# The base of the second residual in a two-layer graph kernel, moved from VectorE to GpSimd

**Profiler page.** The page is one execution under the profiler, slowest core; times in us unless marked ns, Lnnn a source line. Parts: engine busy times, 40 slices in busy tenths (PEclk is TensorE's granted clock), DMA queues, the critical chain, the costliest instruction groups (busy, mean ns, idle before and its releaser), DMA issues.

```text
span 2409.8 us, 39582 instructions
## 1 busy us (share of the span) xinstructions
PE 2369.6 (98%) x11910; PEld 1378.7 (57%) x11910; DVE 1844.8 (77%) x5547; ACT 1048.6 (44%) x1946; POOL 12.1 (1%) x20
## 2 busy tenths in 40 slices
PE   6999999999999999999999999999999999999997
PEld 4555555555555555555555555555555555555553
DVE  6777777777777777777777777777777777777775
ACT  3444444444444444444444444444444444444443
POOL 2000000000000000000000000000000000000000
PEclk8999999999999999999999999999999999999999
DMA  5223323232322333232323323232332333232222
GB/s 186 64 75 82 82 72 82 75 83 72 85 76 78 79 78 83 72 85 74 80 76 81 82 72 83 74 83 72 85 80 75 80 76 83 72 85 77 77 55 55
DMA packets 328659, 191.92 MB, mean 80 GB/s; under 512 B 276720, under 2 KB 293120, under 8 KB 328640
## 3 DMA queue, kind: packets, MB, share of 16 engines
q1 hardware_dynamic: 328384, 190.90, 30.3%
q0 software_dynamic: 256, 0.79, 0.1%
HBM read 90.97 MB, written 33.55 MB: 52 GB/s over the span
## 4 chain that ended last, share of the span: by engine, by line
PE 96%; DVE 2%; ACT 1%; DMA 0%; issue 0%; SPq 0%; DVEq 0%; ACTq 0%
PE u_ps L481 9%; PE u_ps L482 9%; PE h_ps L343 9%; PE u_ps L487 9%; PE h_ps L349 9%; PE h_ps L344 9%; PE l_ps L349 5%; PE xw_ps L344 5%; PE xw_ps L343 5%; PE l_ps L343 5%; PE l_ps L344 5%; PE xw_ps L349 5%; PE l_ps L421 2%; PE gx_ps L358 1%; PE y_ps L504 1%; PE l_ps L427 1%
## 5 line engine op out<-in xcount | busy, mean ns | idle before, releaser
L481 PE MATMUL u_ps<-w_hi,zT_hi 128*128 128x512 f16 x1024 | 391.6, 382 | 4.4 <-DMA zT_lo<-z_lo 4.4
L343 PE MATMUL h_ps<-w_hi,gxT_hi 128*128 128x512 f16 x1024 | 391.2, 382 | 4.3 <-DVE w_lo L958 4.3
L482 PE MATMUL u_ps<-w_lo,zT_hi 128*128 128x512 f16 x1024 | 390.1, 381 | 0.0
L344 PE MATMUL h_ps<-w_lo,gxT_hi 128*128 128x512 f16 x1024 | 389.8, 381 | 0.0
L608 ACT ACTIVATE G_hi<-adj_ps 128x128 f16<-128x128 f32 x128 | 35.4, 277 | 648.3 <-PE y_ps L504 648.3
L888 DVE SCALAR_TENSOR_TENSOR h<-h_ps,dn,b_all 128x512 f32<-128x512 f32 x256 | 191.4, 748 | 79.7 <-PE h_ps L349 78.6
L349 PE MATMUL h_ps<-w_hi,gxT_lo 128*128 128x512 f16 x1024 | 241.9, 379 | 0.0
L487 PE MATMUL u_ps<-w_hi,zT_lo 128*128 128x512 f16 x1024 | 241.9, 379 | 0.0
L343 PE MATMUL xw_ps<-w_hi,xT_hi 128*128 128x512 f32 x512 | 226.5, 442 | 8.9 <-DVE w_lo L956 8.9
L343 PE MATMUL l_ps<-w_hi,xT_hi 128*128 128x512 f32 x512 | 226.3, 442 | 0.0
L768 DVE COPY dsum<-adj_ps 128x2 f32<-128x2 f32 x128 | 20.4, 159 | 252.4 <-ACT G_hi L608 252.4
(11 more groups left out here) (128 smaller groups left out, 4534.8 us busy)
## 6 DMA issues: line engine op xcount, KB each, us to landing
x_in<-in_x_pair SPq DMA_DIRECT2D x128, 512.0 KB, 3.5
out<-y_out SPq DMA_DIRECT2D x128, 256.0 KB, 2.3
adj_in<-in_adj_pair SPq DMA_DIRECT2D x128, 128.0 KB, 2.0
stage_a<-in_W0T SPq DMA_DIRECT2D x4, 512.0 KB, 6.8
stage_b<-in_W1T SPq DMA_DIRECT2D x4, 512.0 KB, 9.9
stage_a<-in_W2T SPq DMA_DIRECT2D x4, 512.0 KB, 5.3
zT_hi<-z_hi SPq DMA_TRANSPOSE x128, 3.3
zT_lo<-z_lo SPq DMA_TRANSPOSE x128, 3.2
```

The costliest lines, as they stand in the source:

```text
L343: nc.tensor.matmul(ps[:, :], hi[:, k * P:(k + 1) * P], w_hi[k], start=(first and k == 0), stop=False)
L344: nc.tensor.matmul(ps[:, :], hi[:, k * P:(k + 1) * P], w_lo[k], start=False, stop=False)
L481: nc.tensor.matmul(u_ps[:, :], zT_hi[:, p, k, :], w2_hi[:, k, :], start=(k == 0), stop=False)
L482: nc.tensor.matmul(u_ps[:, :], zT_hi[:, p, k, :], w2_lo[:, k, :], start=False, stop=False)
```

**Starting point.**

- median of 3 runs: 2412.13 us (2411.05 to 2412.55)
- profiled execution: its time / its span: 2411.67 us / 2409.8 us
- mean granted TensorE clock: 0.994
- busy: TensorE matmul / VectorE / ScalarE / GpSimd: 98% / 77% / 44% / 1%
- chain of waits that ended last: PE 96%, DVE 2%, ACT 1%
- VectorE, 1000 to 1600 us: L913 (bias_y) / L921 (base_y), mean of one: 733 / 691 ns
- VectorE, 1000 to 1600 us: L768 waiting for ScalarE (G_hi): 65.1 us in 32 waits
- start of L931 in two iterations that follow each other: 1201.10 and 1219.48 us

**Task.**

```python
h = jax.nn.relu(hypergraph_conv(x1, adj, W1, b1))
h = layer_norm(h, gamma, beta)
y = hypergraph_conv(h, adj, W2, b2)      # Dn * (H (Be * (H^T (h W2^T)))) + b2
y = y + x1                               # the layer's own residual
x = _layernorm(x1 + y)                   # so 2 * x1 enters the last norm
```

**Patch.** The two fused VectorE operations (scalar_tensor_tensor, L913 and L921) go. GpSimd's program gets a loop over all graphs in which it makes the same base of four operations: x1 + b2, dn2 * v, their sum, and x1 once more. The waits of VectorE are unchanged but for the two operations taken out, and `dve.wait_ge(st0_done, i + 1)` stands ahead of `node_bias_scale` now.

```diff
+            def base(g, p, q):
+                pool.wait_ge(dq_done, g + 1)
+                pool.wait_ge(x1_done, g + 1)
+                if later(g, 1):
+                    pool.wait_ge(bias_done, g)
+                if later(g, 2):
+                    pool.wait_ge(r1_done, g - 1)
+                nc.gpsimd.tensor_tensor(base_y[:, p, :], x1[:, p, :], b2_all[:, :], ALU.add).then_inc(half_done, 1)
+                nc.gpsimd.tensor_scalar_mul(bias_y[:, :], v_all[:, :], dn[:, q, 2:3]).then_inc(beta_done, 1)
+                pool.wait_ge(half_done, g + 1)
+                pool.wait_ge(beta_done, g + 1)
+                nc.gpsimd.tensor_tensor(base_y[:, p, :], base_y[:, p, :], bias_y[:, :], ALU.add).then_inc(bias_done, 1)
+                pool.wait_ge(bias_done, g + 1)
+                nc.gpsimd.tensor_tensor(base_y[:, p, :], base_y[:, p, :], x1[:, p, :], ALU.add).then_inc(base_done, 1)
+
+            pool.wait_ge(v_copied, 1)
+            pool.wait_ge(bias_loaded, 32)
+            for g in range(4):
+                base(g, g % 2, g)
+            with pool.Fori(4, GRAPHS, 4) as i:
+                for e in range(4):
+                    base(i + e if e else i, e % 2, e)
@@ VectorE's functions
-            def beta_part(g, p):
-                dve.wait_ge(dq_done, g + 1)
-                ...
-                nc.vector.scalar_tensor_tensor(out=bias_y[:, :], in0=v_all[:, :], scalar=dn[:, p, 2:3], in1=b2_all[:, :],
-                                               op0=ALU.mult, op1=ALU.add).then_inc(bias_done, 1)
-
-            def base(g, p):
-                ...
-                if later(g, 2):
-                    dve.wait_ge(r1_done, g - 1)
-                nc.vector.scalar_tensor_tensor(out=base_y[:, p, :], in0=x1[:, p, :], scalar=2.0, in1=bias_y[:, :],
-                                               op0=ALU.mult, op1=ALU.add).then_inc(base_done, 1)
@@ VectorE's iteration
-                if within(i - 2, GRAPHS):
-                    beta_part(i - 2, (e + 2) % 4)
@@
                     stats0(i)
+                    dve.wait_ge(st0_done, i + 1)
                     node_bias_scale(i, e)
-                    dve.wait_ge(st0_done, i + 1)
-                if within(i - 2, GRAPHS):
-                    base(i - 2, e % 2)
                 if within(i, GRAPHS):
                     aggregate0()
```

More of the change, by code:

```diff
@@ L212, in two_layer_graph_kernel @@
         u_ready, u_hi_done, u_lo_done = sem("u_ready"), sem("u_hi_done"), sem("u_lo_done")
-        bias_done, base_done = sem("bias_done"), sem("base_done")
+        half_done, beta_done, bias_done, base_done = (
+            sem("half_done"), sem("beta_done"), sem("bias_done"), sem("base_done"))
         y_ready, r1_done, st1_done, mv1_done, sd1_done, rs1_done, nb1_done, y_done = (
@@ L905, in shift_h @@
                                                op0=ALU.mult, op1=ALU.mult).then_inc(nbh_done, 1)
-            def beta_part(g, p):
-                dve.wait_ge(dq_done, g + 1)
[L909 to L912, removed]
-                nc.vector.scalar_tensor_tensor(out=bias_y[:, :], in0=v_all[:, :], scalar=dn[:, p, 2:3], in1=b2_all[:, :],
-                                               op0=ALU.mult, op1=ALU.add).then_inc(bias_done, 1)
-            def base(g, p):
-                dve.wait_ge(bias_done, g + 1)
-                dve.wait_ge(x1_done, g + 1)
-                if later(g, 2):
-                    dve.wait_ge(r1_done, g - 1)
-                nc.vector.scalar_tensor_tensor(out=base_y[:, p, :], in0=x1[:, p, :], scalar=2.0, in1=bias_y[:, :],
-                                               op0=ALU.mult, op1=ALU.add).then_inc(base_done, 1)
             def residual1(g, p):
```

**Predicted.** The prediction took TensorE, busy for 98% of the span, as the bound: 2412.1 + 0 in the loop + 2.2 in the drain + 0.4 at the start = 2414.7 us, range 2411 to 2422.

**Outcome.** New time over old: 1.0016, so close to no change.

| | before | after |
|---|---|---|
| median | 2411.74 us (2410.59 to 2412.94, 20 runs) | 2415.43 us (2413.64 to 2417.33, 20 runs) |
| ratio after / before | | 1.0016, 95% interval 1.0009 to 1.0023 |
| span of the profiled execution | 2409.8 us | 2415.5 us |
| busy: TensorE / VectorE / ScalarE / GpSimd | 98 / 77 / 44 / 1% | 98 / 77 / 43 / 29% |

The kernel became slower by 3.69 us, or 0.16%. The profiled execution of after took 2417.33 us, so its span lies above what the medians would give; its rows serve to find the place, the medians to size it.

The account below looks back on a forecast made before the run.

Parts of the forecast that it names:

- the start: Start of the kernel, before the loop: the change may lose 0.4 us there.
- the drain: Last graphs, where TensorE waits 4.4 us for transposes: shift_h and z_low delayed perhaps 1.2 and 1.0 us, 2.2 in sum.
- The loop: Repeating iterations of 18.38 us: TensorE bounds them and VectorE's changes stay off the path, so 0 us.
- the 1.42 us taken from VectorE: Two VectorE operations removed per graph, 0.73 + 0.69 us: worth nothing in the loop, as VectorE already idles there.
- Four such stretched operations: In the loop shift_h, shift1, z_low and node_bias_scale would lose up to 1.3 us each, 5.2 together, mostly absorbed.
- The mechanism: VectorE operations with two SBUF inputs wait for the GpSimd operation in flight; in the loop up to 1.3 us each.
- The strongest way to the other side: In the loop, mutual stretching makes G_low or adjT_low late for TensorE: 0.1 us in each of 124 iterations, 2427 us.

**Why the prediction came near, and which of its terms were wrong.**

The forecast was 2414.7 us against 2415.43 measured: slower by 2.6 to 3 us expected, 3.69 found. The sum was near by luck: two errors went opposite ways, the start far too small and the drain too large.

**The main cause.** The change costs 3.69 us once, in the start-up. GpSimd makes the bases of graphs 0 and 1 there back to back, from 64.6 to 77.3 us, because neither has to wait for a residual. Each engine stands in the other's way: VectorE then runs normalise_x1 of graph 2 and the eight operations that make the low halves of W2, and GpSimd's operations hold them up: 0.55 to 1.44 us and 5.38 to 7.83 us. TensorE has nothing to do meanwhile: its wait for G_lo, the low half that VectorE makes right after them, grew from 4.6 to 8.4 us. The proof is in kernels that have plain DMA copies in place of the DMA transposes of z, each against the kernel before with the same copies. There the whole change cost 4.66 us. With only these two graphs on GpSimd and the other 126 on VectorE it was 5.05 us; with these two on VectorE and the other 126 on GpSimd, 0.28 us. And the kernel before, with eight GpSimd operations added whose results nobody reads, became 5.53 us slower, so it is the work side by side that costs and not a wait for GpSimd's result.

**The loop, forecast at 0: right.** TensorE stays busy for all 18.38 us of an iteration. In the profiled executions the iterations start 5.48 us later than before in the middle of the span and still 5.48 near its end. The forecast that the 1.42 us taken from VectorE are worth nothing also held, and for one reason more: two VectorE operations of one element per partition, nbh (shift_h) and nb (shift1), wait for GpSimd's add in flight and grow from 0.15 us to 0.88 and 0.82. VectorE is busy for 14.37 us of an iteration instead of 14.15, though two of its operations are gone. Four such stretched operations were foretold; two were found, since nb sits out GpSimd's last add and z_lo, behind it, starts when that add has ended.

**The start, forecast at 0.4 us: this is the step that failed.** The forecast gave no working for the 0.4: it took GpSimd's work as it falls in the loop and didn't ask what else VectorE does when the first two bases are made. The timeline of before shows what these bases meet: right behind normalise_x1 of graph 2 stand eight operations on 128x512 with two operands in SBUF, 5.38 us, and TensorE idles for 4.6 us until VectorE is through with them. The mechanism was the right one, but it was applied to the small operations of the loop and not to these. It measured 3.97 us on VectorE in the profiles, of which 0.62 is a wait (normalise_x1 of graph 2 waits for the base of graph 0) and 3.35 are operations stretched beside GpSimd. The wait itself would hardly be there without the collision: GpSimd's first multiplication took 2.53 us behind a VectorE operation, against 1.57 in the loop. Holding back only the base of graph 1 until the low halves were made returned 3.56 of 4.66 us (with plain copies for the transposes), with both operations at their old length.

**The drain, forecast at 2.2 us: too large.** For the last graphs TensorE waits for z, and the forecast had two VectorE operations on the way to it held up, shift_h (nbh) and z_low, the low half of z. The lag grew there by 0.2 us in the profile, and TensorE's wait for the transposes by 0.3. The delays forecast were 1.2 us for shift_h and 1.0 for z_low. z_low of graph 126 was indeed 1.0 longer (2.23 us for 1.23), but shift_h was not: in the drain it starts at 2379.62 and GpSimd at 2379.68, so shift_h comes first and takes its usual 0.16 us. For graph 127, whose z ends the chain, z_low came first too: it took 1.23 us, and GpSimd's add took 2.17 instead of 1.27.

**The strongest way to the other side, that both engines stretch each other until each iteration loses time: not seen.** GpSimd's four operations took 5.57 us from first start to last end, and normalise_x1 followed 3.6 us later.

**TensorE's clock: in no term of the sum, and a part of what the profiles differ by.** Behind the wait of 8.4 us TensorE went on at 1.2 GHz; it spent 4.96 us there before 2.4 GHz came back, and 3.42 in the kernel before. From G_lo to the first residual1 the changed kernel took 21.95 us against 21.22. In all eight profiles of this case that stretch, less half of its time at 1.2 GHz, is 19.44 to 19.51 us, so the 0.73 us are the clock's price. It is no fixed price of the change: the low time was 2.74 to 6.12 us behind waits of 8.4 us (four profiles) and 3.42 to 5.62 behind waits of 4.6 (three profiles), and 2.74 in the changed kernel with plain copies, 5.62 in its pair. The scatter of the runs goes with the clock too: of the 20 runs of the changed kernel, the nine with a mean granted clock of 0.994 took 2413.64 to 2415.37 us, the eleven with 0.992 or 0.993 took 2415.24 to 2417.33. Whether the longer wait lengthens the low time on average is not shown. Nor is it settled whether the 3.69 us with the transposes and the 4.66 with copies really differ: the 95% interval of the ratio, 1.0009 to 1.0023, is 2.2 to 5.5 us.

**What to carry to other kernels.**

Work moved to an idle engine must be placed against the start-up as well as against the loop: buffers are all free there, so the moved work runs as one block, and its neighbours are one-off operations that the loop doesn't have. A look at the timeline of the start, for the operations on VectorE while TensorE waits, would have shown where this change meets them. And where work has to go to GpSimd, one wait that keeps it out of such a stretch can be worth nearly all of the loss: here 3.56 of 4.66 us. A difference of some microseconds between two profiles is to be checked against the granted clock first: here 1.52 of 5.49 us went with the clock.

**What the runs showed of the hardware.**

A VectorE operation with two inputs in SBUF and a GpSimd add of 128x512 exclude each other: the later one waits for the end of the earlier one. It goes both ways: at 2382.64 us GpSimd's add ran first and z_lo, started at 2382.76, took 2.23 us instead of 1.23; GpSimd's next add, started at 2383.99, then took 2.13 instead of 1.26 and ended after z_lo. The Trainium skill, "SBUF — State Buffer", section "Who interferes with whom", states this as a lock on a port pair that the two engines share, held for the whole instruction and taken by VectorE's operations with two SBUF inputs. For the adds the traces agree: nbh with two inputs in SBUF took 0.88 us for 0.15, while xT_lo, two inputs as well but after GpSimd's last add, kept its 0.66. A VectorE residual with one input in PSUM and one in SBUF kept its 0.69 us at 64.62, in the midst of GpSimd's add of 64.58 to 65.85.

For GpSimd's multiplication by a column they do not agree with a lock for the whole instruction. xT_lo took its usual 0.66 us at 67.86 while the multiplication of 65.84 ran until 68.37, and nb took 0.17 at 2392.65, beside the one of 2392.11 to 2393.68. Held up was only what came at its beginning: the first w_lo, started at 72.66 beside the multiplication of 72.43, took 1.18 us for 0.74 and ended at 73.84, before it (74.17). An estimate: this multiplication got its turn when normalise_x1 ended (72.74), and w_lo, which like the others needs 0.55 us once it is let go, got its own at 73.29, so the multiplication blocked for some 0.55 us; nb came 0.54 us after the start of one and was free. What the multiplication does in that time is not shown.

Less expected was that normalise_x1, with one tensor in SBUF as input, is also held up, 1.44 us for 0.55, and 1.28 beside GpSimd work on tiles of its own. The same section names this case too, a tensor_scalar in a mode that uses both ports. The mode itself is in no trace, but there is a hint of it: normalise_x1 ended 0.28 us after the add that held it up (72.74 and 72.46), operations with two operands of the same size 0.55 after theirs (76.17 and 75.62).

What a VectorE operation loses doesn't depend on its own size but on how much of GpSimd's add is left when it comes: 128x1 columns lost 0.7 us each, 128x512 operations 1.0. On GpSimd, a multiplication of 128x512 by a column took 1.57 us in the loop, an add of two such tiles 1.27.

TensorE's granted clock went from 1.00 to 0.50 in the idle time of the start-up or right behind it. The time that TensorE then worked at 1.2 GHz was 2.74 to 6.12 us in the eight profiles, and it differed between kernels with the same wait; half of it is what it cost.
